# Rounded high and low parts for the projections and values of a masked attention kernel

**Profile.** How to read it: one execution, slowest core, us unless ns; L and a number is a source line. 1 busy time by engine, 2 the same in 40 slices (tenths; PEclk the granted TensorE clock), 3 DMA queues, 4 the chain that set the end, 5 groups by cost and what they waited for, 6 DMA issues and landing times.

```text
span 897.4 us, 15613 instructions
## 1 busy us (share of the span) xinstructions
PE 859.7 (96%) x5414; PEld 433.4 (48%) x5414; DVE 751.9 (84%) x1846; ACT 533.2 (59%) x895; POOL 774.3 (86%) x512
## 2 busy tenths in 40 slices
PE   8999999999999999999999999999999999999865
PEld 3544455445454445444455445445455445554432
DVE  5788878988888978888888988888878988899955
ACT  5656664557645676466764667555774557644542
POOL 3569998889998899988998989988989889998891
PEclk9999999999999999999999999999999999999997
DMA  6101030001500024000330003300042001200021
GB/s 194 60 24 37 12 118 24 13 2 42 158 25 12 2 71 129 25 12 1 107 95 24 13 1 124 101 1 12 25 134 66 12 1 57 86 1 1 24 71 47
DMA packets 40540, 44.11 MB, mean 49 GB/s; under 512 B 1936, under 2 KB 36368, under 8 KB 40464
## 3 DMA queue, kind: packets, MB, share of 16 engines
q1 hardware_dynamic: 39920, 42.87, 15.0%
q10 hardware_dynamic: 544, 0.26, 0.1%
HBM read 34.73 MB, written 8.39 MB: 48 GB/s over the span
## 4 chain that ended last, share of the span: by engine, by line
PE 88%; DVE 4%; POOL 3%; ACT 2%; issue 2%; POOLq 0%; DVEq 0%; ACTq 0%
PE ot_ps L391 24%; PE ps L373 20%; PE ps L425 12%; PE ps L408 9%; PE ps L434 6%; PE ps L379 6%; PE ps L450 5%; PE ps L442 3%; POOL psums L882 2%; DVE ps L573 2%; DVE ps L556 1%; DVE psums L564 1%; PE ps L415 1%; ACT probs L728 0%; PE ps L490 0%
## 5 line engine op out<-in xcount | busy, mean ns | idle before, releaser
L882 POOL TENSOR_TENSOR psums<-psums,probs 128x1024 f32<-128x1024 f32 x188 | 446.9, 2377 | 24.6 <-ACT probs L728 5.6
L728 ACT ACTIVATE probs<-ps 128x512 f32<-128x512 f32 x512 | 292.7, 597 | 222.6 <-DVE ps L556 222.1
L573 DVE CUSTOM_DVE_ANT_0 ps<-ps,mask_n 128x512 f32<-128x512 f32 x512 | 342.2, 717 | 90.9 <-PE ps L408 82.8
L556 DVE SCALAR_TENSOR_TENSOR ps<-mask_t,ps 128x512 f32<-128x512 uint8 x512 | 321.1, 696 | 7.3 <-PE ps L379 7.1
L391 PE MATMUL ot_ps<-probs,v_sb 128*64 128x512 f32 x1024 | 248.1, 605 | 0.0
L373 PE MATMUL ps<-staged 64*128 64x512 f32 x1536 | 231.6, 403 | 14.2 <-DVE mx L573 8.8
L373 PEld LDWEIGHTS ps<-staged 64*128 64x128 f32 x1536 | 145.1, 185 | 67.1 <-DVE mx L573 29.3
L408 PE MATMUL ps<-staged 64*128 64x512 f32 x512 | 115.5, 460 | 3.1 <-ACT staged L739 1.5
L391 PEld LDWEIGHTS ot_ps<-probs,v_sb 128*64 128x64 f32 x1024 | 62.2, 136 | 113.4 <-issue 113.2
L379 PE MATMUL ps<-mrow,sel 64*128 64x512 f32 x512 | 106.0, 393 | 0.0
L408 PEld LDWEIGHTS ps<-staged 64*128 64x128 f32 x512 | 48.4, 184 | 98.3 <-issue 49.6
(11 more groups left out here) (68 smaller groups left out, 596.9 us busy)
## 6 DMA issues: line engine op xcount, KB each, us to landing
adj_u<-in_adj_dram SPq DMA_DIRECT2D x32, 256.0 KB, 4.3
mask_t<-in_adjt_dram SPq DMA_DIRECT2D x32, 256.0 KB, 4.2
y<-in_x_dram SPq DMA_DIRECT2D x16, 512.0 KB, 3.8
xt_sb<-in_xt_dram SPq DMA_DIRECT2D x15, 512.0 KB, 3.6
out_dram<-y SPq DMA_DIRECT2D x15, 512.0 KB, 2.9
xt_sb<-in_xt_dram SPq DMA_DIRECT2D x2, 256.0 KB, 3.4
out_dram<-y SPq DMA_DIRECT2D x2, 256.0 KB, 3.0
wv<-in_wv_dram SPq DMA_DIRECT2D x1, 256.0 KB, 6.3
```

The lines of the kernel that those rows point to most:

```text
L556: nc.vector.scalar_tensor_tensor(out=banks[h][:], in0=mask_t[:, j, f * HALF:(f + 1) * HALF], scalar=-1.0, in1=banks[h][:], op0=ALU.add, op ...
L573: nc.vector.tensor_tensor_reduce(out=banks[h][:], in0=banks[h][:], in1=mask_n[:, i, a * HALF:(a + 1) * HALF], scale=1.0, scalar=-3.0e38, o ...
L728: nc.scalar.activation(probs[n % RING][:, h, a], banks[h][:], ACT.Exp, scale=SCALE * BIG).then_inc(S["p_ready"], 1)
L882: nc.gpsimd.tensor_tensor(out=psums[:, :, f], in0=psums[:, :, f], in1=both[:, :, a], op=ALU.add).then_inc(S["sum_done"], 1)
```

**Timings so far.**

| | before |
|---|---|
| median of 3 runs | 899.4 us (899.29 to 900.45) |
| the profiled execution's own time | 899.79 us |
| its span | 897.4 us |
| granted TensorE clock, mean | 0.993 of full speed |
| TensorE busy | 859.7 us (96%) |
| TensorE weight loads busy | 433.4 us (48%); one of L373: 185 ns |
| VectorE busy | 751.9 us (84%) |
| ScalarE busy | 533.2 us (59%) |
| GpSimd busy | 774.3 us (86%); of it L882, 188 sums of probabilities of 2377 ns |
| GpSimd idle before L852, which waits for ScalarE's L733 | 55.6 us |

**Reference program.**

```python
q, k, v = (split_heads(x @ W) for W in (Wq, Wk, Wv))      # 4 heads of 64
sim = einsum('bhid,bhjd->bhij', q, k) * 64 ** -0.5
attn = softmax(where(adj[:, None], sim, -finfo.max), axis=-1)
out = einsum('bhij,bhjd->bhid', attn, v).transpose(0, 2, 1, 3).reshape(8, 1024, 256)
y = x + out @ Wo + bo
return (y - mean(y)) / sqrt(var(y) + 1e-5)
```

**Patch.** Tokens and the weights of q, k and v are kept twice, as a float32r copy (high part, by ScalarE) and the difference to it (low part, by GpSimd). From the first batch's own phases on, a projection unit is six float32r matmuls over all 128 columns (high times high, low weights times high tokens, high weights times low tokens, for two halves of the features) where it was four float32 calls in column halves, and a value unit is twelve where it was eight; the prologue and the first batch's values keep the float32 form. The token halves are split in blocks 0 and 4 of a batch's first phase, or 2 and 4 in the first batch, and the order of values and projections is shifted. In the fourth and eighth block of a phase the attention stands between the maxima and the scores, and the transposition of the maxima ("mt") after the scores. Of the reciprocal's three steps on GpSimd the middle one goes to ScalarE, and the three are spread over blocks 1 and 2 (5 and 6). In the end, the sums of the last three blocks are taken by TensorE from the probabilities directly instead of by VectorE and GpSimd first.

```diff
-        0: {0: [("prj", (0, 2))], 1: [("o", 0)], 2: [("v", 3)], 3: [("prj", (1, 2))], 4: [("o", 1)], 5: [("o", 2)],
+        0: {0: [("v", 3), ("split", 0)], 1: [("o", 0)], 2: [("prj", (0, 2))], 3: [("prj", (1, 2))], 4: [("o", 1), ("split", 1)], 5: [("o", 2)],
...
-        extra = {0: [("v", 1), ("conv", 3)], 1: [("v", 2)], 2: [("v", 3)], 3: [("prj", (0, 2))], 4: [("prj", (1, 2))],
-                 6: [("prj", (2, 2)), ("conv", 0)], 7: [("prj", (3, 2))]}
+        extra = {0: [("v", 1), ("conv", 3)], 1: [("v", 2), ("split_w", 0)], 2: [("v", 3), ("split", 0)], 4: [("prj", (0, 2)), ("split", 1)],
+                 5: [("prj", (1, 2))], 6: [("prj", (2, 2)), ("conv", 0)], 7: [("prj", (3, 2))]}
...
-        extra = {0: {1: [("o", 0)], 2: [("v", 3)], 4: [("o", 1)], 5: [("o", 2)], 6: [("o", 3)], 7: [("dev", 0)]},
+        extra = {0: {0: [("v", 3)], 1: [("o", 0)], 4: [("o", 1)], 5: [("o", 2)], 6: [("o", 3)], 7: [("dev", 0)]},
...
+        attention = [("att", n - 1)] if n else [("att_before", 7)]
         if n % 4 == 3:
-            order += [("max", (n, 0)), ("max", (n, 1)), ("s", (n, 0)), ("s", (n, 1))]
+            order += [("max", (n, 0)), ("max", (n, 1))] + attention + [("s", (n, 0)), ("s", (n, 1)), ("mt", n // 4 + 1)]
         else:
-            order += [("max", (n, 0)), ("s", (n, 0)), ("s", (n, 1)), ("max", (n, 1))]
-        order += [("att", n - 1)] if n else [("att_before", 7)]
-        if n % 4 == 3:
-            order.append(("mt", n // 4 + 1))
+            order += [("max", (n, 0)), ("s", (n, 0)), ("s", (n, 1)), ("max", (n, 1))] + attention
         order += after.get(n, [])
         if n % 4 == 1:
             order.append(("l", 0 if n > 4 else 1))
-        blocks.append(order + extra.get(n, []))
+        order += extra.get(n, [])
+        if n % 4 == 2:
+            order.append(("newton", 0 if n > 4 else 1))
+        blocks.append(order)
...
+        x_parts = [sb(f"x_{part}", [P, KT, N], F32R) for part in ("hi", "lo")]
+        w_parts = [[sb(f"w{n}_{part}", [P, KT, D], F32R) for part in ("hi", "lo")] for n in ("q", "k", "v")]
...
 
-                if b > 0:
-                    sp.wait_ge(S["prj_full"], n_prj(b * 2 - 1, 2 * f + 1))
-                    sp.wait_ge(S["v_full"], n_four(b - 1, 2 * f + 1))
+                if b == 1:
+                    sp.wait_ge(S["prj_full"], n_prj(1, 3))
+                    sp.wait_ge(S["v_full"], n_four(0, 2 * f + 1))
+                elif b > 1:
+                    sp.wait_ge(S["xl_done"], n_half(b - 2, f))
...
+            def project(b, pp, k, bank):
+
+                which, f = UNITS[k]
+                xh, xl = x_parts
+                wh, wl = w_parts[which]
+                pe.wait_ge(S["wl_done"], 3)
+                pe.wait_ge(S["xh_done"], n_half(b - 1, f))
+                for weights, tokens in ((wh, xh), (wl, xh), (wh, xl)):
+                    if tokens is xl:
+                        pe.wait_ge(S["xl_done"], n_half(b - 1, f))
+                    for kt in range(KT):
+                        last = nc.tensor.matmul(bank[:], weights[:, kt, pp * P:(pp + 1) * P], tokens[:, kt, f * HALF:(f + 1) * HALF],
+                                                start=weights is wh and tokens is xh and kt == 0, stop=tokens is xl and kt == KT - 1)
+                last.then_inc(S["prj_full"], 1)
+
             def values(c, bank):
+                xh, xl = x_parts
+                wh, wl = w_parts[2]
+                terms = ((xh, wh), (xh, wl), (xl, wh))
+                for t in range(2):
+                    j = 2 * c + t
+                    for n, (tokens, weights) in enumerate(terms):
+                        for kt in range(KT):
+                            last = nc.tensor.matmul(bank[:, t * D:(t + 1) * D], tokens[:, kt, j * P:(j + 1) * P], weights[:, kt, :],
+                                                    start=(n == kt == 0), stop=(n == 2 and kt == KT - 1))
+                last.then_inc(S["v_full"], 1)
+
+            def first_values(c, bank):
+
...
             end = 2 * B - 1
-            pe.wait_ge(S["n_done"], n_half(end, 0))
-            bank, = take("o", 0, B, 0)
-            output(0, bank)
+            first, = take("o", 0, B, 0)
             banks = [take("l", 1, B, 0)[0], take("l", 1, B, 0)[0]]
-            attend_tile(end, T - 1, 0)
-            pe.wait_ge(S["sum_done"], n_sum(end, T - 2))
-            for c in range(2):
-                qs = slice(c * HALF // 2, (c + 1) * HALF // 2)
-                for h in range(2):
-                    nc.tensor.matmul(banks[c][h * DH:(h + 1) * DH, 0:HALF // 2], ones[:], psums[:, h, 1, qs], start=True, stop=False)
-                for h in range(2):
-                    nc.tensor.matmul(banks[c][h * DH:(h + 1) * DH, 0:HALF // 2], ones[:], probs[(T - 1) % RING][:, h, 0, qs],
-                                     start=False, stop=False)
+            parts = [probs[n % RING][:, :, a] for n in (5, 6, 7) for a in range(2)]
+            for n, part in enumerate(parts[:5] + [psums[:, :, 1]]):
+                if n == 4:
+                    pe.wait_ge(S["n_done"], n_half(end, 0))
+                    output(0, first)
+                    attend_tile(end, T - 1, 0)
+                if n == 5:
+                    pe.wait_ge(S["sum_done"], n_sum(end, 4))
+                for c in range(2):
+                    for h in range(2):
+                        nc.tensor.matmul(banks[c][h * DH:(h + 1) * DH, 0:HALF // 2], ones[:], part[:, h, c * HALF // 2:(c + 1) * HALF // 2],
+                                         start=n == 0, stop=False)
             pe.wait_ge(S["p_ready"], n_unit(end, T - 1, 1, 1))
             for c in range(2):
                 qs = slice(c * HALF // 2, (c + 1) * HALF // 2)
                 for h in range(2):
-                    last = nc.tensor.matmul(banks[c][h * DH:(h + 1) * DH, 0:HALF // 2], ones[:], probs[(T - 1) % RING][:, h, 1, qs],
+                    last = nc.tensor.matmul(banks[c][h * DH:(h + 1) * DH, 0:HALF // 2], ones[:], parts[5][:, h, qs],
                                             start=False, stop=True)
...
-            def sum_block(n):
-
-                for a in range(2):
-                    dve.wait_ge(S["p_ready"], n_unit(2 * B - 1, n, a, 1))
-                    dve.wait_ge(S["sum_done"], n_sum(2 * B - 1, n - 1) + a)
-                    nc.vector.tensor_tensor(out=psums[:, :, 1], in0=psums[:, :, 1], in1=probs[n % RING][:, :, a],
-                                            op=ALU.add).then_inc(S["sum_done"], 1)
...
-                            if last and pp == 1 and idx == (7, 1):
-                                sum_block(6)
...
+            def split_tokens(b, f):
+
+                fs = slice(f * HALF, (f + 1) * HALF)
+                act.wait_ge(xt_in[f], 16 * b + 16)
+                if b > 1:
+                    act.wait_ge(S["prj_full"], n_prj(b * 2 - 1, 2 * f + 1))
+                    act.wait_ge(S["v_full"], n_four(b - 1, 2 * f + 1))
+                nc.scalar.copy(x_parts[0][:, :, fs], xt_sb[:, :, fs]).then_inc(S["xh_done"], 1)
+
+            def split_weights():
+                for n, late in enumerate(("wq2_in", "wk2_in", "wv_in")):
+                    act.wait_ge(S[late], 16)
+                    nc.scalar.copy(w_parts[n][0][:], w_sb[n][:]).then_inc(S["wh_done"], 1)
+
+            def complement(count, queries):
+
+                act.wait_ge(S["newton"], count * 3 - 2)
+                nc.scalar.activation(sums[:, queries], sums[:, queries], ACT.Identity, bias=two[:, 0:1], scale=-1.0).then_inc(S["newton"], 1)
...
-            def near_to_exact(count, queries):
+            def ratio(count, queries):
 
                 l, r = sums[:, queries], rsum[:, queries]
                 pool.wait_ge(S["r_near"], count * 2)
                 nc.gpsimd.tensor_tensor(out=l, in0=l, in1=r, op=ALU.mult).then_inc(S["newton"], 1)
-                pool.wait_ge(S["newton"], count * 3 - 2)
-                nc.gpsimd.tensor_tensor(out=l, in0=two[:, 0:1].to_broadcast([P, queries.stop - queries.start]), in1=l,
-                                        op=ALU.subtract).then_inc(S["newton"], 1)
+
+            def exact(count, queries):
+                l, r = sums[:, queries], rsum[:, queries]
                 pool.wait_ge(S["newton"], count * 3 - 1)
                 nc.gpsimd.tensor_tensor(out=r, in0=r, in1=l, op=ALU.mult).then_inc(S["newton"], 1)
 
-            def exact_reciprocal(s, f):
-                near_to_exact(n_half(s, f), slice(f * HALF, (f + 1) * HALF))
+            def low_tokens(b, f):
+                fs = slice(f * HALF, (f + 1) * HALF)
+                pool.wait_ge(S["xh_done"], n_half(b - 1, f))
+                nc.gpsimd.tensor_tensor(out=x_parts[1][:, :, fs], in0=xt_sb[:, :, fs], in1=x_parts[0][:, :, fs].bitcast(F32),
+                                        op=ALU.subtract).then_inc(S["xl_done"], 1)
+
+            def low_weights():
+                for n in range(3):
+                    pool.wait_ge(S["wh_done"], n + 1)
```

(86 more changed lines are left out.)

2 lines of the change are left out of this document (removed).

**Estimate beforehand.** The prediction took TensorE to bound the kernel, with GpSimd having to follow. It summed 899.4 - 25 (units, seven batches) - 5 (row sums at the end) = 869 us, range 858 to 885.

**Outcome.** The kernel now needs 2.9% less time.

The kernel takes 873.84 us after the change (median of 4 runs, 873.34 to 874.36) against 899.86 us before (4 runs): 26.0 us less, a ratio of 0.9711 with a 95% interval of 0.9694 to 0.9728.

A forecast was written before the change was run, and what follows sets the result against it.

The forecast's parts named there:

- TensorE bounds the kernel: Where the change acts, 450 to 560 us, about one batch: TensorE busy 108.46 of 110.00 us, GpSimd 100.24, VectorE 93.93.
- The price of a rounded pass: In projection and value units: one full rounded pass over 512 columns takes 0.23 to 0.26 us.
- The saving: Eight projection units a batch save 0.4 us each, four value units 0.3 each: 4.4 us a batch on the path.
- GpSimd's part: Per batch GpSimd gains two subtractions of 2.4 us, gives ScalarE four steps of 1.04, keeps about four microseconds of slack.
- near 101 us a batch: GpSimd's forecast load per batch after gaining the subtractions and giving reciprocal steps to ScalarE.
- the 3.6 of 4.4 us: Of the units' 4.4 us a batch, 3.6 counted because of GpSimd's limited slack; 25 us in seven batches.
- The end: At the end, ones against the probabilities directly remove L528's 6.9 us wait for VectorE's sums, at more matmuls: 5 us.
- The rival: Low parts 1.5 us late at 14 halves, 21 us; value units weight-load bound, 20 us; near 910 us; slower 0.07.

**Why the prediction was right.**

The time and its direction came out as forecast, 873.8 us where 869 was said, but the sum reached it with terms of the wrong size. The main cause is that TensorE's row of work became 2.9 us shorter in every batch (107.6 to 104.7 us), by two things of about the same weight, rounded units and a better place for the attention, and that GpSimd, with one step of the reciprocal moved to ScalarE and the steps spread, could follow. Taking one part out of the changed kernel at a time shows it: with projections and values in float32 again it takes about 8 us more, with the attention back behind the scores about 8.5, with the reciprocal's three steps back on GpSimd, one behind the other, about 12, and with the row sums at the end taken again from GpSimd's and VectorE's sums 1.5. That is 30 us where the change gave 26, since the parts lean on one another.

- That TensorE bounds the kernel and would go on doing so was right. After the change it is busy 104.99 of 105.00 us in a batch.
- The price of a rounded pass was right: 0.23 to 0.26 us was said, and the middle passes of a unit take 0.235. The saving was mis-sized. The prediction let a batch's units save 4.4 us, 0.4 a projection and 0.3 a value unit; against float32 units in the same order they saved 1.1 us a batch. Two things were left out. The first and last pair of passes of a projection unit take 0.58 and 0.55 us instead of 0.47, so the unit takes 1.60 us and not 1.4 (a value unit 1.62 and not 1.5). And the float32 group ahead of a rounded unit takes 0.1 us longer (attention 1.77 to 1.87), so of the 2.6 us that the units gained in a batch 1.2 went at once to their neighbours. The Trainium skill ("FP8 and Floating Point Precision", TensorE Precision Notes) says that true float32 takes four passes. Eight passes of 0.235 us would make the old projection unit 1.88 us, an estimate with this page's count; it took 1.81, which agrees roughly, so the count of passes was not what failed.
- The step that failed most is one that was not in the sum: the attention between maxima and scores was given no price. In the kernel before, moved alone, it gives 11.0 us (888.2 us against 899.3). The cause shows in the timelines: the first scores behind four maxima want the PSUM bank of the unit ahead of the maxima, as six banks go round in a ring. ScalarE reads a projection's bank twice, and TensorE stood 0.61 us for it in each block with a projection ahead; behind a value unit, whose bank ScalarE reads once, it stood about 0.1. The attention takes no new bank and now fills that time. The page before had shown idle time ahead of these scores, 8.8 us that it puts down to VectorE's reading of the maxima, and the prediction passed over it:

```profile
L373 PE MATMUL ps<-staged 64*128 64x512 f32 x1536 | 231.6, 403 | 14.2 <-DVE mx L573 8.8
```

- GpSimd's part was judged nearly right. The prediction counted two subtractions more and four steps less a batch and left it some four microseconds of slack; measured, it is busy 98.8 of 105 us, waits 3.6, and the rest is gaps between its instructions. (The "near 101 us a batch" was read off 110 us as one batch; a batch before took 107.6, and GpSimd was busy 98 us of it.) That the new reciprocal is needed is shown: with all three steps back on GpSimd, one behind the other, it is busy 101.07 of 105 us without one wait for another engine, the batch takes 106.4 us, and TensorE waits for its sums. Moving the step and spreading the three were not tried apart. But GpSimd did not cap the units' gain, as the 3.6 of 4.4 us had it; TensorE did.
- The end was mis-attributed. The prediction gave 5 us to row sums taken straight from the probabilities. The end did become 6.1 us shorter, 51.2 to 45.1, but with the old row sums put back it is 46.5 and the kernel takes only 1.5 us more. With the old reciprocal put back instead it is 48.2, 3.1 us longer, so the larger part came from GpSimd being earlier there. TensorE's wait for VectorE's sums was 6.9 us before; with the old row sums behind the new reciprocal it is 3.59, since VectorE no longer waits 1.7 us for GpSimd's last sum, and its own two sums take 4.2 us instead of 6.5, one of them clear of GpSimd's bias additions.
- The rival, low parts that reach TensorE late and value units bound by weight loads, did not come about. No projection or rounded value matmul of the changed kernel has idle time of TensorE ahead of it, and twelve weight loads of 190 ns fit into a value unit of 1.62 us, as they overlap.

So the sum came out near by luck, through errors that met. Measured, the kernel became 19.3 us shorter up to its last transposition of the maxima and 6.1 us at the end. The prediction put the first part down to the units alone, 25 us where they are worth about 8, the row sums at the end were put 3.5 us too high, and the place of the attention, worth 8.5 to 11, and part of the reciprocal's worth were missing. How the gain divides to the microsecond can't be said, since the parts don't add.

**What to carry to other kernels.**

Where a diff moves steps in a list that all engines walk, price the move as carefully as the new arithmetic: count the buffers that neighbouring steps want at once, find who frees each of them and when, and look for a step that needs none of them to put between. Where a profile names the engine that ended a wait, hold it against the order in which the buffers go round. Price a shorter product by its group and the groups on either side, from start to start, not by passes alone. And when an added step lands on an engine that is nearly full, look at what else the change takes off it, since that can be what lets the gain through.

**What was not expected of the hardware.**

A float32 group takes 0.10 us longer when a rounded group comes next instead of a float32 one: the attention 1.87 us against 1.77, the row sums 0.96 against 0.86. And a unit of rounded matmuls over all rows between groups over half of the rows or columns pays about 0.1 us at its first and at its last pair. What causes it was not tried: all float32 groups here also work in halves of 64 columns and all rounded ones over 128, so whether the type or the shape costs the time stays open.

A VectorE sum of two 128x1024 float32 tiles took 1.23 us with GpSimd idle, and 2.95 to 3.27 us where GpSimd's bias additions ran beside it for all or part of the time.

At the end TensorE's clock fell in a wait. Busy times with the granted clock (third column from the end) for the same stretch of the kernel with the old row sums at the end, with one microsecond out of it, and then of the kernel after:

```profile
847.00:860.00 13.00, 9.41 (x52) 4.76 (x52) 8.16 (x8) 2.89 (x6) 3.14 (x3) 0.74 0.00 1
853.00:854.00 1.00, 1.00 (x8) 0.50 (x6) 0.12 (x1) 0.00 (x0) 0.00 (x0) 0.50 0.00 0
```

```profile
847.00:860.00 13.00, 12.25 (x106) 9.20 (x108) 4.80 (x7) 3.51 (x8) 3.78 (x3) 1.00 0.01 4
```

With the old row sums TensorE stood 3.59 us and the mean granted clock of the stretch is 0.74 of full speed; from 851 to 856 us it is 0.50, the lower of the two levels (1.2 of 2.4 GHz), and a matmul of the row sums takes 634 ns where it takes 379 in the kernel after. There TensorE stood 1.61 us, partly within the stretch, and the clock stays at 1.00.
